# Last attention normalised on ScalarE, and whole rows scattered for the second mixture

**Profile.** How to read it: one execution, slowest core, us unless ns; L and a number is a source line. 1 busy time by engine, 2 the same in 40 slices (tenths; PEclk the granted TensorE clock), 3 DMA queues, 4 the chain that set the end, 5 groups by cost and what they waited for, 6 DMA issues and landing times.

```text
span 710.0 us, 15776 instructions
## 1 busy us (share of the span) xinstructions
PE 586.0 (83%) x4993; PEld 511.3 (72%) x4993; DVE 482.2 (68%) x1556; ACT 370.3 (52%) x918; POOL 327.3 (46%) x340
## 2 busy tenths in 40 slices
PE   6789999999984577609988840899999999999993
PEld 5567777777753476508877720799999999999993
DVE  4854999999978768726889971466574846657461
ACT  4558888888861256603444320556282745628250
POOL 2210355554556336621376775425565456455504
PEclk9999999999975979958999955699999999999998
DMA  8997111000000356745457212143636345362502
GB/s 290 349 384 306 33 45 38 23 8 11 13 13 10 103 150 196 209 154 210 158 128 128 83 46 82 53 134 46 160 57 150 119 74 170 43 159 51 97 8 30
DMA packets 55879, 80.24 MB, mean 113 GB/s; under 512 B 14502, under 2 KB 44418, under 8 KB 53776
## 3 DMA queue, kind: packets, MB, share of 16 engines
q1 hardware_dynamic: 41744, 62.41, 28.4%
q0 software_dynamic: 14080, 17.15, 11.8%
HBM read 44.03 MB, written 42.32 MB: 122 GB/s over the span
## 4 chain that ended last, share of the span: by engine, by line
PE 56%; DVE 16%; issue 11%; DMA 6%; POOL 5%; ACT 4%; POOLq 1%; DVEq 1%; ACTq 0%; SPq 0%
PE psum L1657 17%; PE psum L1681 16%; DMA la_ac<-shares 3%; PE psum L449 2%; PE psum L542 2%; PE psum L468 2%; PE psum L1278 2%; PE psum L1696 2%; PE psum L1002 2%; POOL table L1539 1%; DMA shares<-m_yw,m_target 1%; PE psum L477 1%; PE psum L495 1%; DVE ha_q L785 1%; ACT ha_probs L571 1%
## 5 line engine op out<-in xcount | busy, mean ns | idle before, releaser
L1635 POOL DMA_INDIRECT out<-m_yw,m_slots x48 | 73.6, 1533 | 95.1 <-DVE m_yw L1791 83.1
L1681 PE MATMUL psum<-m_w2h,m_hh 128*128 128x256 f32 x320 | 92.4, 289 | 0.0
L820 POOL DMA_INDIRECT rows<-ha_row,ha_to x64 | 65.9, 1030 | 55.6 <-DVE ha_row L723 37.5
L1681 PE MATMUL psum<-m_w2h,m_hl 128*128 128x256 f32 x320 | 90.1, 281 | 0.0
L1681 PE MATMUL psum<-m_w2l,m_hh 128*128 128x256 f32 x320 | 89.8, 281 | 0.0
L1799 DVE TENSOR_TENSOR m_hl<-m_hf,m_hh 128x644 fp32r<-128x644 f32 x64 | 53.0, 828 | 40.7 <-ACT m_hh L1745 38.8
L1739 ACT ACTIVATE m_hf<-psum 128x644 f32<-128x644 f32 x64 | 45.1, 704 | 65.3 <-PE psum L1657 65.2
L571 ACT ACTIVATE ha_probs<-psum,ha_shift 128x128 f32<-128x128 f32 x256 | 73.6, 383 | 9.2 <-DVE ha_shift L648 9.0
L1624 POOL DMA_INDIRECT m_x<-z,m_slots x48 | 56.8, 1183 | 45.7 <-DMA m_slots<-table 33.2
L1681 PEld LDWEIGHTS psum<-m_w2h,m_hh 128*128 128x128 f32 x320 | 60.4, 189 | 1.5 <-DVE m_hl L1799 1.4
L1681 PEld LDWEIGHTS psum<-m_w2l,m_hh 128*128 128x128 f32 x320 | 60.3, 189 | 0.0
(11 more groups left out here) (271 smaller groups left out, 1558.7 us busy)
## 6 DMA issues: line engine op xcount, KB each, us to landing
raw<-in_w SPq DMA_DIRECT2D x16, 1024.0 KB, 5.0
rows<-zeros SPq DMA_DIRECT2D x4, 2176.0 KB, 19.0
shares<-zeros SPq DMA_DIRECT2D x4, 2048.0 KB, 17.1
la_ac<-shares SPq DMA_DIRECT2D x16, 512.0 KB, 4.8
m_x<-rows SPq DMA_DIRECT2D x20, 272.0 KB, 3.5
m_raw<-in_moe SPq DMA_DIRECT2D x20, 192.0 KB
z<-la_z SPq DMA_DIRECT2D x16, 128.0 KB, 3.5
out<-la_base SPq DMA_DIRECT2D x16, 128.0 KB
```

What stands on the lines that cost most here:

```text
L820: pool.indirect_dma_start(out=k.rows0, out_offset=bass.IndirectOffsetOnAxis(ap=to[:, t.quad, n:n + 1], axis=0), in_=row[:, t.quad], in_off ...
L1635: pool.indirect_dma_start(out=k.out, out_offset=bass.IndirectOffsetOnAxis(ap=slots[0:n, c_.par, c, 0:1], axis=0), in_=yw[0:n, c, :], in_of ...
L1681: mm = pe.matmul(bank[B_Y + c % 2][0:n, 0:D], part[:, f, c * P:c * P + n], w[:, f], start=f == 0 and j == 0, stop=f == FC1 - 1 and j == 2)
```

**Timings so far.**

| what | before |
|---|---|
| time, median of 3 runs | 710.13 us (709.75 to 711.97) |
| the profiled execution: time, span | 712.84 us, 710.0 us |
| PE, DVE, ACT, POOL busy, whole span | 83%, 68%, 52%, 46% |
| 290 to 300 us (first mixture): PE, DVE, ACT busy | 7.25, 7.59, 6.61 of 10 us |
| 350 to 360 us (last attention): PE, DVE, ACT busy | 9.88, 9.52, 4.71 of 10 us |
| 420 to 440 us (passage to the second mixture): PE, DVE, POOL busy | 0.25, 5.63, 10.89 of 20 us |
| 440 to 450 us: PE busy, granted clock | 4.32 of 10 us, 0.50 |
| 540 to 600 us (second mixture): PE, DVE, POOL busy | 60.00, 36.55, 31.83 of 60 us |

**Reference program.**

```python
h = _L0_tok_ref(x)                                  # attention within segments, tokens thinned by 2
h = h + _L0_attn_ref(_layernorm(h), ...)            # 16 heads
h = h + _L0_ffn_ref(_layernorm(h), ...)             # first mixture: 32 experts, best 4, 256 places each
h = h + _L1_attn_ref(_layernorm(h), Qw, Kw, Vw)     # last attention
h = h + _L1_ffn_ref(_layernorm(h), ...)             # second mixture

def _L1_attn_ref(x, Qw, Kw, Vw):
    Q = x @ Qw; K = x @ Kw; V = x @ Vw
    scores = einsum('bqd,bkd->bqk', Q, K) / sqrt(256) + causal_mask
    return einsum('bqk,bkd->bqd', softmax(scores), V)

def _L1_ffn_ref(x, router_w, w1, w2):               # x: normalised rows
    k_probs, k_idx = top_k(softmax(x @ router_w.T), 2)
    k_probs = k_probs / sum(k_probs)
    rank = place of each (token, choice) within its expert;  keep = rank < 641
    buf[expert, slot] += keep * x[token]
    out_buf = silu(buf @ w1) @ w2
    return sum(out_buf[expert, slot] * keep * k_probs) + x
```

**Patch.** ScalarE now makes both normalised rows of the last attention and the output base, from a factor and an offset that VectorE prepares per row; the scores' scale moves to the copy of the projections, so that the row maximum is negated in its own instruction. TensorE's turn of the incoming row stands behind the weighted sum. All 16 tiles are unrolled. The router's rows stay in a ring of eight tiles with choices, weights and target places behind each row, and GpSimd scatters these 262-element rows into `rows1` by expert and place; the store of `z1`, the table and the gather are gone. The second mixture reads an expert's rows with plain transfers and finds weight and target on VectorE. In the first mixture VectorE casts ahead of the activations, and only the making of the targets waits for earlier stores. `rows1` (8 x 656 rows) is zeroed early; the zeroing of the spare rows of `z1` and of the output, and the table's initial store, are gone.

```diff
 E1, K1, CAP1, I1 = 8, 2, 641, 1024
-STRIDE1 = 768
...
+ROW1 = D + 3 * K1
+CHOICES1, WEIGHTS1, TARGETS1 = (slice(D + n * K1, D + (n + 1) * K1) for n in range(3))
...
-    n1 = (E1 * STRIDE1 + P) // P
     with nullcontext(k.tiles) as ctx:
...
+            sp.wait_ge(S("init_made"), QV)
             view = k.rows0.rearrange("(p c) w -> p c w", p=P)
...
-                sp.dma_start(view, bc(k.zeros[:, 0:D].unsqueeze(1), view.shape)).then_inc(S("zero_rows_set"), 16)
             view = k.shares[0:TOKENS * K0, :].rearrange("(p c w) d -> p c (w d)", p=P, w=2)
             share = view.shape[1] // 4
             for c in range(4):
                 part = view[:, c * share:(c + 1) * share]
                 sp.dma_start(part, bc(k.zeros[:].unsqueeze(1), part.shape)).then_inc(S("zero_rows_set"), 16)
             sp.wait_ge(S("rows0_set"), 64)
-            sp.wait_ge(S("zero_rows_set"), 96)
+            sp.wait_ge(S("zero_rows_set"), 64)
+
+            view = k.rows1.rearrange("(p c) w -> p c w", p=P)
+            sp.dma_start(view, bc(k.zeros[:, 0:ROW1].unsqueeze(1), view.shape)).then_inc(S("rows1_set"), 16)
+            sp.wait_ge(S("rows1_set"), 16)
...
@@ -1115,12 +1109,14 @@
             def mine_of(m, v, lap):
 
                 dve.wait_ge(S(f"m0_x{v}"), lap * 16 + 16)
-                dve.wait_ge(S(f"m0_stored{v}"), (lap + 1) * 16 * SC)
                 dve.scalar_tensor_tensor(mine[:, v], x[:, v, :, D:D + 2 * K0], order_f[:, bass.ds(m, 1)],
                                          x[:, v, :, D + 2 * K0:ROW], ALU.is_equal, ALU.mult).then_inc(S("m0_mine"), 1)
                 dve.wait_ge(S("m0_mine"), m + 1)
                 dve.tensor_reduce(found[:, v], mine[:, v].rearrange("p c (w n) -> p c w n", w=2), AX.X, ALU.add).then_inc(S("m0_found"), 1)
+
+            def places(m, v, lap):
                 dve.wait_ge(S("m0_found"), m + 1)
+                dve.wait_ge(S(f"m0_stored{v}"), (lap + 1) * 16 * SC)
                 dve.tensor_tensor(target[:, v], found[:, v, :, 1], k.spare[:], ALU.add).then_inc(S("m0_target"), 1)
             dve.wait_ge(S("m0_order_f"), 1)
             for v in range(2):
@@ -1129,6 +1125,10 @@
             with dve.Fori(0, count) as i:
                 for pair in range(TURN // 2):
                     both = [(i * TURN + v, v % 2, v) for v in (2 * pair, 2 * pair + 1)]
+
+                    for m, u, v in both:
+                        dve.wait_ge(S("m0_h"), m + 1)
+                        cast(u, (v + 2) % TURN, i * 2 + v // 2 + 1)
                     for m, u, v in both:
                         dve.wait_ge(S("m0_sg"), m + 1)
                         dve.tensor_tensor(hf[:, u], sg[:, u], bank[B_H + u][:, CAP0:2 * CAP0], ALU.mult).then_inc(S("m0_hf"), 1)
@@ -1136,9 +1136,9 @@
                         dve.wait_ge(S("m0_hh"), m + 1)
                         dve.tensor_tensor(hl[:, u], hf[:, u], hh[:, u].bitcast(F32), ALU.subtract).then_inc(S("m0_hl"), 1)
                     for m, u, v in both:
+                        places(m, v, i)
+                    for m, u, v in both:
                         lower(m + 2, u)
-                    for m, u, v in both:
...
@@ -1223,14 +1226,10 @@
                         n = a.const - 3
                         sp.dma_start(k.raw[n - 1][:], k.io[f"w{n}"][0]).then_inc(S(f"m1_raw{n}"), 16)
                 if r := at(5):
-                    r.made(sp, S("la_z3"))
-                    sp.dma_start(k.z1[bass.ts(r.t, P), :], z3[:, r.par]).then_inc(S(f"la_stored{r.par}"), 16)
-
                     r.made(sp, S("la_base"))
                     sp.dma_start(k.out[bass.ts(r.t, P), :], base[:, r.par]).then_inc(S(f"la_out{r.par}"), 16)
             steps(sp, body, TILES, DEPTH, FIRST, TURN)
             for par in range(2):
-                sp.wait_ge(S(f"la_stored{par}"), 16 * TILES // 2)
                 sp.wait_ge(S(f"la_out{par}"), 16 * TILES // 2)
...
@@ -1250,12 +1249,6 @@
                     p.made(pe, S("la_probs"))
                     p.before(pe, S("la_pT"), 1)
                     pe.transpose(bank[B_PT][:, 0:P], probs[:, p.par], k.ident[:]).then_inc(S("la_pT_turned"), 1)
-                if f:
-                    f.made(pe, S("la_z"))
-                    f.before(pe, S("la_zT"), 1)
-                    for c in range(KD):
-                        mm = pe.transpose(bank[B_ZT][:, c * P:(c + 1) * P], z[:, f.par, c * P:(c + 1) * P], k.ident[:])
-                    mm.then_inc(S("la_zT_turned"), 1)
...
@@ -1270,6 +1263,12 @@
                     p.before(pe, S("la_h"), 1)
                     pe.matmul(bank[B_O][:, 0:D], pT[:, p.par], v[:, p.par], start=True, stop=True).then_inc(S("la_o"), 1)
                 if f:
+                    f.made(pe, S("la_z"))
+                    f.before(pe, S("la_zT"), 1)
+                    for c in range(KD):
+                        mm = pe.transpose(bank[B_ZT][:, c * P:(c + 1) * P], z[:, f.par, c * P:(c + 1) * P], k.ident[:])
+                    mm.then_inc(S("la_zT_turned"), 1)
+                if f:
                     f.made(pe, S("la_zT"))
...
                                                k.wqkv1[:, n, d, c * P:(c + 1) * P], zT[:, f.par, d],
                                                start=d == 0, stop=d == KD - 1)
                     mm.then_inc(S("la_qk_projected"), 1)
-                if r:
-                    r.made(pe, S("la_z3"))
-                    r.before(pe, S("la_z3T"), 1)
-                    for c in range(KD):
...
                     mm.then_inc(S("la_v_projected"), 1)
+                if r:
+                    r.made(pe, S("la_z3"))
+                    r.before(pe, S("la_z3T"), 1)
+                    for c in range(KD):
+                        mm = pe.transpose(bank[B_Z3T][:, c * P:(c + 1) * P], row[:, r.const % ROWS, c * P:(c + 1) * P], k.ident[:])
...
@@ -1312,14 +1311,19 @@
                     p.before(act, S("la_o"), 2)
                     act.copy(pT[:, p.par], bank[B_PT][:, 0:P]).then_inc(S("la_pT"), 1)
                 if f:
+                    f.made(act, S("la_less"))
+                    f.before(act, S("la_zT_turned"), 2)
+                    act.activation(z[:, f.par], k.h[:, f.t, :], ACT.Identity, bias=less[:, f.par:f.par + 1],
+                                   scale=k.rstd[:, bass.ds(f.t, 1)]).then_inc(S("la_z"), 1)
+                if s:
+                    s.made(act, S("la_shift"))
+                    s.before(act, S("la_pT_turned"), 2)
+                    act.activation(probs[:, s.par], bank[B_S][:, 0:P], ACT.Exp, bias=shift[:, s.par:s.par + 1],
+                                   accum_out=total[:, s.par:s.par + 1]).then_inc(S("la_probs"), 1)
+                if f:
                     f.made(act, S("la_zT_turned"))
                     f.before(act, S("la_v_projected"), 2)
                     act.copy(zT[:, f.par].rearrange("p c q -> p (c q)"), bank[B_ZT][:, 0:D]).then_inc(S("la_zT"), 1)
-                if s:
-                    s.made(act, S("la_shift"))
-                    s.before(act, S("la_pT_turned"), 2)
-                    act.activation(probs[:, s.par], bank[B_S][:, 0:P], ACT.Exp, bias=shift[:, s.par:s.par + 1], scale=scale,
-                                   accum_out=total[:, s.par:s.par + 1]).then_inc(S("la_probs"), 1)
                 if cc:
                     cc.made(act, S("r1_centred"))
...
                 if f:
                     f.made(act, S("la_qk_projected"))
                     f.before(act, S("la_scores"), 2)
-                    act.copy(qk[:, f.par].rearrange("p n c q -> p (n c q)"), bank[B_QK][:]).then_inc(S("la_qk"), 1)
+                    act.activation(qk[:, f.par].rearrange("p n c q -> p (n c q)"), bank[B_QK][:], ACT.Copy, scale=side_scale
+                                   ).then_inc(S("la_qk"), 1)
+                if r:
+                    r.made(act, S("la_less3"))
+                    r.before(act, S("la_z3T_turned"), 2)
+                    if r.const >= ROWS:
+                        act.wait_ge(S(f"r1_scattered{r.const % ROWS // 2}"), r.const // ROWS * 32 * K1)
+                    act.activation(row[:, r.const % ROWS, 0:D], k.h[:, r.t, :], ACT.Identity, bias=less3[:, r.par:r.par + 1],
+                                   scale=k.rstd[:, bass.ds(r.t, 1)]).then_inc(S("la_z3"), 1)
+                if f:
+                    f.made(act, S("la_v_projected"))
+                    f.before(act, S("la_o"), 2)
+                    act.copy(v[:, f.par], bank[B_V][:, 0:D]).then_inc(S("la_v"), 1)
                 if r:
                     r.made(act, S("la_z3T_turned"))
                     r.before(act, S("la_logits"), 2)
                     act.copy(z3T[:, r.par].rearrange("p c q -> p (c q)"), bank[B_Z3T][:, 0:D]).then_inc(S("la_z3T"), 1)
-                if f:
-                    f.made(act, S("la_v_projected"))
-                    f.before(act, S("la_o"), 2)
-                    act.copy(v[:, f.par], bank[B_V][:, 0:D]).then_inc(S("la_v"), 1)
+                if r:
+                    if r.const >= 2:
```

(153 more changed lines are left out.)

26 lines of the change are left out of this document (6 added, 20 removed).

**After the run.** The kernel now needs 2.8% more time.

The change made the kernel slower: 730.86 us (median of 4 runs, 729.86 to 732.48) against 711.05 us for the kernel before on the same chip, ratio 1.0278 [1.0244, 1.0313]. The profiled execution's span grew from 710.0 to 729.6 us.

What follows compares the result with a forecast made beforehand. TensorE and VectorE, both nearly full, were taken to bound the last attention, a transfer chain the passage, TensorE the second mixture. From 710 us, 8 (passage), 3 (last attention) and 4 (first mixture) were subtracted: 695 us, range 685 to 704.

Steps and rivals of the forecast that it cites:

- room for three more passes: Last attention: ScalarE, busy 4.71 of 10 us, was said to have room for three more passes per tile.
- The way to the other side: Last attention: ScalarE's in-order queue lengthens 16 steps by 1.2 us, 19 us in all, ending at 714 us; slower: chance 0.03.
- Half a microsecond less on VectorE per step: Last attention: VectorE loses some 0.5 us per tile, 8 us over 16; TensorE, as full, lets perhaps 3 us through.
- The passage, 8 us saved: From last table scatter's landing to second mixture's first turn: 12.1 us, with plain reads estimated at 4 us; 8 us saved.
- The turn at 446.86 us: Taken as the second mixture's first turn, ending the 12.1 us counted from the last table scatter's landing at 434.74 us.
- The first mixture, 4 us saved: First mixture: VectorE's 6.1 us wait for stores before the row search moves behind work TensorE needs; 4 us counted.
- The second mixture's own time stays: Second mixture: TensorE is full and GpSimd's gathers cost nothing, so its own 200 us stay.

**Why the prediction was wrong.**

The prediction was 695 us with a range of 685 to 704; the changed kernel took 730.86 us against 711.05. The main cause of the loss is the order in which ScalarE and TensorE meet in the last attention: a step took 7.10 us instead of 5.47, 24.4 us over 15 steps. Two parts of the change make it together. ScalarE makes the normalised rows late in its queue, the incoming one behind the copy of the turned probabilities and the router's behind the copy of the projections. And TensorE's turns, the transpositions whose results ScalarE copies, were moved behind the products that had kept TensorE at work during those copies: the incoming row's behind the weighted sum, and the router row's behind the value projection. With both taken back, but ScalarE still making both rows, only earlier, the kernel took 703.92 us, 1.3% below the kernel before on the same chip.

| rows made | TensorE's order | time, us | ratio to before | step, us (mean of 15) |
|---|---|---|---|---|
| VectorE (kernel before) | old | 711.05 | 1 | 5.47 |
| ScalarE, late (the change) | new | 730.86 | 1.0278 | 7.10 |
| ScalarE, late | old | 726.53 | 1.0181 | 6.97 |
| ScalarE, early | new | 721.81 | 1.0150 | 6.43 |
| ScalarE, early | old | 703.92 | 0.9866 | 5.48 |
| VectorE | new | 721.9 | 1.0120 | 6.40 |
| VectorE | old | 703.18 | 0.9862 | 5.41 |

All rows but the first hold the rest of the change. The ratios are to the kernel before on the same chip: 711.05 us for the change, 710.24 us for early rows in the new order, 713.89 us for the other four. In the means, late rows alone cost 6.97 - 5.48 = 1.49 us a step, the new order alone 6.43 - 5.48 = 0.95 us, both together 7.10 - 5.48 = 1.62 us. Of these 1.62 us some 0.29 us are three steps of 8.5 to 8.7 us at a lower granted clock, 4.4 us in all; the full-clock steps are 7.21 us with the change, 7.35 us with late rows alone and 6.72 us with the new order alone.

The two costs do not add up, since in the new order TensorE has work while ScalarE makes the late rows. The weighted sum runs meanwhile, and the turn of the incoming row no longer waits, where it waited 0.85 us in the old order; the value projection runs meanwhile, and the turn of the router's row waits 0.31 us instead of 1.17. So taking back one of the two repairs little. No run moves one row or one turn by itself; the shares of the single rows and turns are read from these waits.

- **That ScalarE, busy 4.71 of 10 us, had room for three more passes.** The step that failed: in the sum the passes cost nothing. The room was there, as the kernel with early rows and TensorE's old order shows (5.48 us a step with the same passes), but the change did not put the passes into it: they stood between copies that TensorE was waiting for. With the rows late and TensorE's order of before, TensorE waited 0.85 us for the incoming row and 1.17 us for the router's row in a step. In one such step the router row's factors were ready at 381.18 us; ScalarE stood idle for 2.03 us until the projections ended, began their copy at 383.68 us and the row only behind it, at 384.17 us. The Trainium skill, page "TensorE: Matmul & The Clock Gate", section "Architectural detail: the array is 16× 32×32, not 1× 128×128", says that ScalarE and VectorE take their queues strictly first in, first out, and that TensorE's queue can pull weight loads ahead of matmuls in flight. The trace agrees: ScalarE's idle 2.03 us were not used for the row, and the turn that waited 1.17 us was not passed by the value projection behind it, which needed nothing of that row.
- **TensorE's own order had no term in the sum.** The prediction did not ask what ran while each copy was made. With the rows back on VectorE, so that no normalisation stood on ScalarE, the new order alone left waits of 0.35, 0.46 and 0.52 us a step and the kernel took 721.9 us instead of 703.18 with the old order.
- **The way to the other side that the prediction named.** Its mechanism, ScalarE's in-order queue lengthening each step, was right, though it is only one of the two parts. It was priced at 1.2 us a step and 714 us; the late rows alone measured 1.49 us a step, and the whole 1.62. A kernel slower by over 0.3%, as at 714 us, had been given a chance of 0.03.
- **Half a microsecond less on VectorE per step, of which 3 us come through.** None did. TensorE and ScalarE alternated, and VectorE fell from 18.39 us busy of 20 (340 to 360 us) to 11.31. Even with TensorE's old order and early rows the step is 5.48 us with the rows on ScalarE, against 5.41 us with them on VectorE: VectorE's relief is worth nothing that shows here.
- **The passage, 8 us saved.** Mechanism right, size a little off: from the last scatter's landing to the first matmul of the hidden layer 14.4 us became 8.0, so 6.4 us. The turn at 446.86 us that the prediction counted to was not the first but the last of the first expert's turns; the first had begun at 442.6 us. To the last turns it was 12.1 us before and 5.7 us after, again 6.4 us.
- **The first mixture, 4 us saved.** Nearly nothing came: from VectorE's first split of activations to the first read of the shares, 61.8 us became 61.5. The 6.1 us wait of the search is gone, and the casts, put first, wait 11.7 us for TensorE's matmuls and for weights that have not landed. TensorE gained nothing: from 240 to 312 us it waited 7.2 us for casts and 5.1 us for the split of the hidden rows before, and 12.8 us for that split alone after. The wait changed its owner. This rests on the two traces, and no run isolates it.
- **The second mixture's own time stays.** It did, though it is longer than the 200 us that the prediction named: from the first hidden matmul to the end 260.8 us became 261.0.

The 2.5 us by which the last attention began later are within what varies without a change up to there: among five profiled variants of the changed kernel, equal to it up to the last attention, the first copy of the projections started between 322.5 and 327.7 us.

**What to carry to other kernels.**

A free half of an engine says nothing about where its queue is free: before work is moved to an engine, walk one step of the pipeline in order of time and put each new instruction into a gap that it has ahead of a wait, not behind one. When two engines hand work to each other, name for each hand-over the instruction that covers it, and do not move that instruction. Undoing one of two such faults may show little, because each hides part of the other; vary both.

**What was not expected of the hardware.**

- A normalisation took 0.60 us on ScalarE (128x256, from SBUF, with a per-row bias and factor) against 0.41 us on VectorE, while a plain copy of 128x256 from PSUM took 0.37 us on ScalarE. The Trainium skill, page "ScalarE: Activation LUTs", section "What ACT_TABLE_LOAD costs", gives 186 ns and 0.833 ns an element for an activation with immediate bias and scale, and about 93 ns more for each per-row operand; for 256 elements and two such operands that is an estimate of 0.585 us. The trace agrees with its 0.60 us.
- The granted clock was lower in the kernel whose TensorE read busier. In the changed kernel TensorE was busy 31.83 us of the 40 us from 345 to 385 us and its mean granted clock was 0.91, with slices at 0.83 and 0.86; with TensorE's order of before and the rows still late it was busy 28.61 us of the same stretch and the clock stayed at 1.00, the 2.4 GHz level. Part of the 31.83 us is the lower clock itself, since sixteen projections took 3.58 us in a slow step and 2.05 us in a full-clock one; by count, the two traces record 193 and 204 matmuls there. So busy time alone does not say which kernel keeps its clock, and what made the difference was not found.
